# A selective scan in two passes over batch pairs, with the next stage's work placed between its steps

## What was changed

The scan is done in two passes: batches 0 and 1, then batches 2 and 3. A step is 128x512, and there are 64 of them. The softplus is done in four chunks of 512; one stands ahead of the scan, three between steps of the first pass. The delta broadcast has three banks instead of two tiles of two banks, the delta*u broadcast two instead of one. The first batch's feed-forward, its layernorm (one half of 128 rows at a time) and its first six pieces stand between steps of the second pass, by the positions in FIRST_ORDER; so do the outputs of the first pass, the product of Wv and Wo, and the splits of the weights, whose subtractions are now on GpSimd. Relu moves from VectorE to ScalarE. Wo, Wk and Wv are loaded ahead of the scan.

```diff
-SOFT = [(0, slice(0, 512)), (0, slice(512, 1024)), (1, slice(0, 1024))]
-SPLIT = [(0, 0), (1, 0), (0, 1), (1, 1), (2, 0), (2, 1)]
-NSUM_LAG = 4
+HALF = T // 2
+STEPS = 2 * ST
+CHUNKS = [(et, hf) for hf in range(2) for et in range(2)]
+NSUM_LAG = 5
 HC = 4
 HB = 3
-def by_pool(t):
-    return t % 4 == 3
-def pool_tiles(t):
...
+FIRST_ORDER = {
+    "pe": [("B", 1, 9.6), ("C", 1, 9.7), ("chunk", 1, -1.9), ("chunk", 2, 10.6), ("chunk", 3, 21.2),
+           *[("G", g, 32.6 + .9 * g) for g in range(4)],
+           ("yT", 0, 35.6), ("yT", 1, 36.1), ("piece", 0, 37.7), ("piece", 1, 39.2), ("f_xqT", 0, 40.3), ("f_up", 0, 41.7), ("f_up", 1, 44.6),
+           ("piece_T", 0, 46.6), ("f_hT", 0, 47.6), ("f_down", 0, 48.7), ("piece_T", 1, 49.2), ("f_hT", 1, 50.7), ("f_down", 1, 51.8),
+           ("c_lnT", 0, 52.6), ("piece", 2, 53.7), ("c_lnT", 1, 55.6), ("piece", 3, 56.7), ("piece_T", 2, 57.5), ("piece_T", 3, 58.9),
+           ("piece", 4, 60), ("piece", 5, 61.5), ("piece_T", 4, 63.6), ("piece_T", 5, 65.9), ("yT", 2, 65.6), ("yT", 3, 65.8)],
+    "act": [("abs", 1, -0.6), ("expm", 1, 0.4), ("onep", 1, 1.4), ("ln", 1, 2.4), ("relu", 1, 2.6),
...
+            ("y_out", 0, 18.6), ("y_gate", 0, 20.4), ("y_out", 1, 34.6), ("y_gate", 1, 34.7), ("y_out", 2, 50.6), ("y_gate", 2, 50.8),
+            ("x1", 0, 36.4), ("f_stat", 0, 36.5), ("x1", 1, 37.4), ("f_norm", 0, 38.3), ("f_quant", 0, 39.2), ("piece", 0, 40.2),
+            ("f_xqT", 0, 40.8), ("piece", 1, 41.6), ("f_peak", 0, 44.4), ("f_scale", 0, 45.5), ("f_scale2", 0, 45.6), ("f_round", 0, 46.5),
+            ("piece_T", 0, 47.1), ("f_hT", 0, 48.1), ("f_peak", 1, 47.4), ("f_scale", 1, 48.5), ("f_scale2", 1, 48.6), ("f_down", 0, 49.3),
+            ("f_round", 1, 49.5), ("piece_T", 1, 49.9), ("c_stat", 0, 50.3), ("f_hT", 1, 51.2), ("c_xn", 0, 51.6), ("f_down", 1, 52.4),
+            ("c_stat", 1, 53.2), ("c_lnT", 0, 53.6), ("c_xn", 1, 54.5), ("piece", 2, 56.2), ("c_lnT", 1, 56.5), ("piece_T", 2, 58.1),
+            ("piece", 3, 58.6), ("piece_T", 3, 59.4), ("piece", 4, 61.7), ("piece", 5, 63.3), ("piece_T", 4, 65.5), ("piece_T", 5, 66.3),
+            ("y_out", 3, 65.3), ("y_gate", 3, 65.4), ("x1", 2, 66.2), ("x1", 3, 66.4)],
+    "pool": [*[("wk_lo", g, 29.6 + .8 * g) for g in range(4)], *[("wq_lo", k, 40.3 + 1.1 * k) for k in range(4)],
...
+    for n in range(STEPS):
+        for name, ahead in (("broadcast", 2.5), ("exp", 1.5), ("dbu", 1.05), ("scan", 0), ("hc", -0.9)):
+            yield before_heads(n - ahead), name, n
+        if n >= STEPS - NSUM_LAG:
+            yield before_heads(n + 1.7), "nsum", n
+        if by_pool(n):
+            yield before_heads(n - 2.45), "ucopy", n
...
     after = AFTER.get(engine, {})
-    for _, name, k in sorted(((t + after.get(name, 0), name, k) for t, name, k in plan() if name in mine), key=lambda e: e[0]):
+    first = {(name, k): before_heads(pos) for name, k, pos in FIRST_ORDER[engine]}
+    events = [(t + after.get(name, 0), name, k) for t, name, k in plan() if name in mine and (name, k) not in first]
+    for _, name, k in sorted(events + [(t, name, k) for (name, k), t in first.items()], key=lambda e: e[0]):
         mine[name](k)
...
-        Bs, Cs = bcz[:, 0:T], bcz[:, T:2 * T]
+        Bs = [bcz[:, T * hf:T * hf + HALF] for hf in range(2)]
+        Cs = [bcz[:, T * hf + HALF:T * hf + T] for hf in range(2)]
         sz = bcz[:, 2 * T:4 * T].rearrange("p (i l) -> p i l", i=NT)
-        XD = rA[:, 0:4096].rearrange("p (s t) -> p s t", s=4)
-        XU = rA[:, 4096:8192].rearrange("p (s t) -> p s t", s=4)
+        XD = [rA[:, 4096 * hf:4096 * hf + 2048].rearrange("p (s t) -> p s t", s=4) for hf in range(2)]
+        XU = [rA[:, 4096 * hf + 2048:4096 * hf + 4096].rearrange("p (s t) -> p s t", s=4) for hf in range(2)]
         ctxTr = work[:, 0:T]
         selr = work[:, T:2 * T].rearrange("p (j m) -> p j m", j=8)
...
+        dab, dex, dln = [work[:, 2048 + 512 * i:2560 + 512 * i] for i in range(3)]
+        wdt = work[:, 3584:4096].rearrange("p (k e) -> p k e", k=2)
+        dBu = [work[:, 4096 + HALF * i:4096 + HALF * (i + 1)] for i in range(2)]
+        hb = [work[:, 5120 + HALF * i:5120 + HALF * (i + 1)] for i in range(HB)]
+        hC = [work[:, 6656 + HALF * i:6656 + HALF * (i + 1)] for i in range(HC)]
+        ucopy = work[:, 8704:9216]
...
+        dA = [ps[:, bank, :] for bank in range(3)]
+        UBC_BANK = (3, 4)
+        YT_BANK = (6, 7, 2, 3)
+        Y_BANK = 5
+        PRE, POST = ps[:, 6, :], ps[:, 7, :]
...
-            sp.wait_ge(s["wq_done"], 5)
-            sp.dma_start(Wqr, d["Wq"]).then_inc(s["ld_wq"], 16)
-            sp.wait_ge(s["dlo_done"], 12)
+            sp.dma_start(G[:, :, :].rearrange("p h o -> p (h o)"), d["Wo"]).then_inc(s["ld_wo"], 16)
+            sp.wait_ge(s["conv_done"], 4)
             sp.dma_start(Wkr, d["Wk"]).then_inc(s["ld_wk"], 16)
-            sp.wait_ge(s["hc_done"], ST + 1)
-            sp.dma_start(Gf, d["Wo"]).then_inc(s["ld_wo"], 16)
-            sp.wait_ge(s["yT_done"], 2 * B)
-            sp.dma_start(stage[:, 4096:6144], d["WvT"]).then_inc(s["ld_wv"], 16)
+            sp.wait_ge(s["sel_ready"], 1)
+            sp.wait_ge(s["ctx_split"], 2)
+            sp.dma_start(work[:, 0:2048], d["WvT"]).then_inc(s["ld_wv"], 16)
+            sp.wait_ge(s["wq_done"], 1 + QUANT // 3)
+            sp.dma_start(stage[:, 0:4096], d["Wq"]).then_inc(s["ld_wq"], 16)
             sp.wait_ge(s["x2_done"], NT)
...
+            def chunk(c):
+                et, hf = CHUNKS[c]
+                if c >= 1:
+                    pe.wait_ge(s["dlo_done"], 4 * c)
+                if c == 2:
+                    pe.wait_ge(s["u_done"], 4)
+                    pe.wait_ge(s["bc_evac"], 4)
+                from_u(PRE, wdt[:, :, et * P:et * P + P], hf).then_inc(s["pre_done"], 1)
...
+            def nsum(n):
+                group, jj = divmod(n, JT)
+                pe.wait_ge(s["hc_done"], n + 1)
+                if jj == 0 and group >= 1:
+                    pe.wait_ge(s["yevac"], group)
+                pe.matmul(ps[:, Y_BANK, :], nwin[:, P - CH - CH * jj:2 * P - CH - CH * jj], hC[n % HC],
+                          start=(jj == 0), stop=(jj == JT - 1)).then_inc(s["nsum_done"], 1)
...
-            for t in range(ST):
...
-                for hf in range(2):
-                    last = pe.matmul(ps[:, UBC_BANK + hf, :], sel[:, j, :], XU[:, g, 512 * hf:512 * hf + 512],
-                                     start=True, stop=True)
-                last.then_inc(s["ubc_done"], 1)
...
-                if t >= 2:
-                    pe.wait_ge(s["scan_done"], t - 1)
-                for hf in range(2):
-                    last = pe.matmul(ps[:, DELTA_BANK[t % 2] + hf, :], sel[:, j, :], XD[:, g, 512 * hf:512 * hf + 512],
-                                     start=True, stop=True)
-                last.then_inc(s["dbc_done"], 1)
...
+            def broadcast(n):
+                hf, t = divmod(n, ST)
...
+                if n >= 2:
+                    if by_pool(n - 2):
+                        pe.wait_ge(s["ucopied"], pool_steps(n - 1))
...
+                pe.matmul(ps[:, UBC_BANK[n % 2], :], sel[:, j, :], XU[hf][:, g, :], start=True, stop=True).then_inc(s["ubc_done"], 1)
+                if n >= NSUM_LAG:
+                    nsum(n - NSUM_LAG)
+                if n >= 3:
+                    pe.wait_ge(s["scan_done"], n - 2)
+                pe.matmul(dA[n % 3], sel[:, j, :], XD[hf][:, g, :], start=True, stop=True).then_inc(s["dbc_done"], 1)
...
+            def soft_relu(c):
+                act.wait_ge(s["dabs"], c + 1)
+                act.activation(PRE, PRE, ACT.Relu, bias=ec[:, CHUNKS[c][0], 1:2]).then_inc(s["drelu"], 1)
...
+            def decay(n):
+                act.wait_ge(s["dbc_done"], n + 1)
+                act.activation(past_first(dA[n % 3]), past_first(dA[n % 3]), ACT.Exp,
+                               scale=nacol[:, n % ST:n % ST + 1]).then_inc(s["exp_done"], 1)
...
-            for t in range(ST):
-                act.wait_ge(s["dbc_done"], t + 1)
-                act.activation(past_first(dA[t % 2]), past_first(dA[t % 2]), ACT.Exp,
-                               scale=nacol[:, t:t + 1]).then_inc(s["exp_done"], 1)
-                if t + 1 < ST and by_pool(t + 1):
...
-                dve.tensor_tensor(dBu[t % 2], both_banks(UBC_BANK), Bs, ALU.mult).then_inc(s["dbu_done"], 1)
...
-            dbu(0)
-            for t in range(ST):
-                if t + 1 < ST and not by_pool(t + 1):
-                    dbu(t + 1)
-                if t == JT + NSUM_LAG - 1:
...
+            def dbu(n):
+                if by_pool(n):
+                    return
+                hf = n // ST
+                dve.wait_ge(s["ubc_done"], n + 1)
+                if n >= 2:
+                    dve.wait_ge(s["scan_done"], n - 1)
+                if n % ST == 0:
+                    dve.wait_ge(s["bc_evac"], 2 * hf + 1)
...
+            def scan(n):
+                dve.wait_ge(s["exp_done"], n + 1)
```

(130 more changed lines are left out.)

552 lines of the change are left out of this document (241 added, 311 removed).

## The computation

```python
u = silu(conv(in_proj_w @ ctx) + conv_b);  B_, C_, dt = split(x_proj_w @ u)
delta = softplus(dt_proj_w @ dt + dt_proj_b)              # 256 channels, 16 states each
for t in range(256):                                      # for each batch
    state = state * exp(delta_t * A) + (delta_t * u_t) * B_t
    y_t = sum_over_states(state * C_t)
x = x + tanh(g0) * ((y + D * u) * silu(layernorm(x)))
x = x + tanh(g1) * bitlinear(gelu(gelu(bitlinear(layernorm(x), w1))), w2)
q, k, v = rmsnorm(ln(x) @ Wq), rmsnorm(ctx @ Wk), ctx @ Wv   # ln: layernorm
x = x + tanh(g2) * (softmax(q @ k.T * scale) @ v) @ Wo    # 16 heads
x = x + tanh(g3) * moe(layernorm(x))                      # 8 experts, 2 of them chosen, and a shared one
```

## The kernel as it stood

| what | before |
|---|---|
| median of three executions | 697.12 us (695.99 to 697.93) |
| profiled execution, its time | 698.05 us |
| its span | 696.3 us |
| busy in the span: PE / DVE / ACT / POOL | 88% / 72% / 48% / 57% |
| mean granted TensorE clock | 0.954 |
| first scan operation starts (L1022) | 44.87 us |
| first product of scores starts (L553) | 228.3 us |

### One profiled run, no edit

One profiled execution on the slowest core, in us unless ns is written; L12 is line 12 of the kernel. 1 busy time (PEld: TensorE's weight loads), 2 busy tenths in 40 slices (PEclk: granted clock), 3 DMA queues, 4 the chain that ended last, 5 costly groups with the idle time before them and its releaser, 6 DMA issues.

```text
span 696.3 us, 9082 instructions
## 1 busy us (share of the span) xinstructions
PE 611.0 (88%) x2900; PEld 457.0 (66%) x2900; DVE 502.6 (72%) x999; ACT 336.0 (48%) x642; POOL 394.0 (57%) x336
## 2 busy tenths in 40 slices
PE   5968776887467699989999899999999899999996
PEld 3534333443244488867878678788888667787785
DVE  4699988896977777868998689966876574344323
ACT  2863375534441754468444784355444553333331
POOL 1027799997126767867678676687855222222222
PEclk9967899999696999999999999999999999999999
DMA  9000000041300000000000000200000201110001
GB/s 318 20 1 0 0 0 1 7 174 52 130 0 1 0 1 1 2 0 2 1 1 0 1 1 1 92 0 1 1 1 0 67 24 46 46 47 24 1 0 61
DMA packets 8062, 19.66 MB, mean 28 GB/s; under 512 B 1416, under 2 KB 4872, under 8 KB 7248
## 3 DMA queue, kind: packets, MB, share of 16 engines
q1 hardware_dynamic: 7936, 18.73, 7.9%
q0 software_dynamic: 80, 0.36, 0.2%
HBM read 18.04 MB, written 1.05 MB: 27 GB/s over the span
## 4 chain that ended last, share of the span: by engine, by line
PE 46%; DVE 24%; issue 6%; ACT 3%; POOL 1%; POOLq 0%; DVEq 0%; ACTq 0%
PE ps L348 16%; PE ps L666 6%; PE ps L553 6%; PE ps L576 5%; PE ps L585 5%; DVE hs L1172 3%; PE ps L543 2%; PE ps L563 2%; DVE work L1022 2%; DVE rr L1148 2%; PE ps L652 1%; DVE stage L1166 1%; ACT work L830 1%; DVE stage L1164 1%; DVE G L1022 1%
## 5 line engine op out<-in xcount | busy, mean ns | idle before, releaser
L830 ACT ACTIVATE work<-ps,hs,rq 128x256 f32<-128x256 f32 x128 | 71.0, 559 | 101.2 <-DVE hs L1177 98.9
L1425 POOL TENSOR_TENSOR rK<-work,rK 128x512 fp32r<-128x512 f32 (+1 forms) x28 | 36.0, 1287 | 96.3 <-ACT rK L878 96.3
L348 PE MATMUL ps<-rA 128*128 128x512 f32 (+1 forms) x304 | 78.9, 393 | 1.1 <-DVE x L1193 1.1
L1394 POOL TENSOR_TENSOR work<-work 128x512 f32<-128x512 f32 x64 | 66.7, 1041 | 22.6 <-ACT work L823 22.0
L409 PE MATMUL ps<-work,nwin 128*128 128x512 f32 x128 | 66.8, 649 | 13.1 <-POOL work L1355 10.1
L1414 POOL TENSOR_TENSOR work<-work,hs 128x512 f32<-128x512 f32 x64 | 66.5, 1040 | 11.8 <-DVE hs L1182 11.8
L1172 DVE TENSOR_REDUCE hs<-ps 128x2 f32<-128x512 f32 x64 | 44.0, 688 | 38.7 <-PE ps L553 38.2
L1355 POOL TENSOR_TENSOR work<-work,bcz 128x1024 f32<-128x1024 f32 x21 | 51.5, 2460 | 34.8 <-DVE work L1022 34.7
L585 PE MATMUL ps<-G,work 128*128 128x256 f32 x256 | 67.1, 385 | 2.0 <-DVE work L1188 1.6
L553 PE MATMUL ps<-stage 128*128 128x256 f32 x256 | 66.4, 382 | 0.0
L576 PE MATMUL ps<-work,ctxn 128*128 128x256 f32 x256 | 66.4, 382 | 0.0
(11 more groups left out here) (220 smaller groups left out, 1385.5 us busy)
## 6 DMA issues: line engine op xcount, KB each, us to landing
bcz<-in_moe SPq DMA_DIRECT2D x14, 384.0 KB, 3.2
stage<-in_w SPq DMA_DIRECT2D x2, 1024.0 KB, 8.9
stage<-in_Wq SPq DMA_DIRECT2D x1, 2048.0 KB, 7.7
G<-in_Wo SPq DMA_DIRECT2D x1, 2048.0 KB, 8.8
x<-in_x SPq DMA_DIRECT2D x1, 1024.0 KB, 7.1
cstage<-in_Wk SPq DMA_DIRECT2D x1, 1024.0 KB, 9.8
stage<-in_WvT SPq DMA_DIRECT2D x1, 1024.0 KB, 4.8
out<-work SPq DMA_DIRECT2D x4, 256.0 KB, 2.2
```

What stands on the lines that cost most here:

```text
L348: last = pe.matmul(out, a, r, start=(n == 0), stop=(n == len(terms) - 1))
L830: act.activation(Pb[n % 4][:, qt, :], ps[:, n % 2, qt * S:qt * S + S], ACT.Exp, bias=hs[:, n % 4, 2 + qt:3 + qt], scale=rq[:, (n // GRP) % ...
L1394: pool.tensor_tensor(psq[p % 2], praw[p % 4], praw[p % 4], ALU.mult).then_inc(s["psq_done"], 1)
```

## Measured

The kernel now needs 2.0% more time.

The changed kernel takes 711.8 us (median of four, 711.42 to 712.14) where the kernel before took 697.5 in the same comparison: a ratio of 1.0203, 95% interval 1.0178 to 1.0229. It is slower by 14 us; 680 us were forecast. The profiled execution has a span of 709.8 us against 696.3.

A forecast was written before the change was run, and what follows sets the result against it. VectorE, then a dependent chain, was taken as the bound: 36 + 106 + 51 = 193 us, plus 12 stalls and 5 outputs, 210 against 228; less 1 to 2 given back, about 17 us saved: 680 us, 80% range 664 to 693.

The forecast's parts named there:

- the first scores' work at 210 us: End of the second pass: work for the first attention scores was to start at 210 us, against 228 before.
- First scan at 36 us: Start of the scan: with one softplus chunk of 512 ahead, the first scan was to start at 36 us, not 44.9.
- Half steps cost half plus a little: Scan in two passes: four half-size steps were to take about 6.65 us, 64 steps 106 us.
- 51 us of work added: VectorE's queue during the scan: softplus 16 us, tail work 39 less some 8 of weight splits, early outputs 4.
- The tail's work: Between scan and first scores: about 39 us of VectorE work up to 228 us, to move between scan steps.
- the 4 us for early outputs: VectorE's queue during the scan: outputs done early were to add 4 us.
- 17 us of gaps: Up to the first scores: 12 us of stalls from hops queued behind scan operations, 5 us for the last outputs.
- The way to slower that the prediction named: Second pass: chain hops waiting on four in-order queues, over 35 us of stalls, kernel about 703 us; slower: 0.11.
- 1 to 2 us given back in the first heads: First attention heads: crowding by the second batch's feed-forward was to cost 1 to 2 us.

## Afterwards

### Why the prediction was wrong

**The main cause.** VectorE sets the pace of the scan, and the change gives it 19.2 us more to do there, for which too little is saved elsewhere. With the scan in two passes of 128x512, and the feed-forward and pieces behind the scan as before, VectorE was busy in the scan for 129.3 us instead of 110.1, the scan took 141.3 us instead of 120.6, and the kernel 714.7 us against 698.5. By line, 9.0 us of it are the price of scans and products of half size; 6.1 are softplus that stood ahead of the scan before, and 6.8 outputs and updates of x that stood behind it (together 21.9, as instructions overlap). In exchange that scan started only 3.7 us earlier, and the stretch behind it, up to the first scores, got only 3.3 us shorter. Laying the chain between the steps won back 2.9 us of the 16.2. That VectorE's queue is what the time goes by was shown by taking 12.5 us of VectorE's work out of those passes (the softplus of the second one, which that kernel leaves out): the scan fell by 12.7 us, with VectorE's idle time unchanged.

**What failed at the root.** The prediction took the stretch between the scan and the first scores (the tail, 62.8 us before) for time that could largely be hidden between the scan's steps, although its own rows showed VectorE, which the scan keeps nearly saturated, busy there for 14 to 19 us in 20. From the first scan to the first scores VectorE was busy for 156.6 of 183.4 us: with the same work on VectorE, 26.8 us of idle time were all that an overlap could win. By its own terms (106 us of steps and 51 us of other work) the prediction gave VectorE 157 us, as much as before, and so rested on an earlier start and fewer gaps alone. VectorE got 166.7 us. The prediction did not price the two passes by themselves against the scan of before.

Its sum put the first scores' work at 210 us; they started at 231.6. Term by term:

- *First scan at 36 us.* It came at 42.3. Abs started at 27.9 us instead of the 25.9 of the kernel before, and VectorE waited 3.42 us for a broadcast that stood on TensorE behind the next softplus chunk. That is 6.3 us in all. Some 2 us of it are scatter between executions: in two other runs with the same instructions up to there the scan came at 40.2 and 40.4 us, with waits of 2.9 and 3.0 us.
- *Half steps cost half plus a little: 106 us for 64 steps; 51 us of work added.* VectorE was busy for 166.7 us instead of 157, 9.7 more. The scans and products took 111 us (64 of 1.211, 49 of 0.687), 5 more. The tail's work was read at 39 us from rows that begin at 180 us, but the scan had ended at 165.5: VectorE was busy in the whole tail for 46.5 us, of which the 4 us for early outputs cover only a part. And moved instructions got longer: in the second pass VectorE's instructions took some 13 us above the shortest instance of the same line, in the tail of before some 2.5. The rows that priced them came from a tail in which GpSimd was busy for 23.7 of 62.8 us; in the second pass it was busy for 73.1 of 102.3. With GpSimd's product with C cut to a quarter (the rest left out), VectorE's busy time in the second pass fell by 7.5 us and the kernel to 704.0 us. Against all this, a part of the 39 us, the start of the second batch's feed-forward, now stands behind the first scores; the shares were not separated further.
- *17 us of gaps: 12 for stalls, 5 for the last outputs.* They were 22.6 us: 6.1 and 10.5 in the passes, 6.0 behind the last scan. In those last 10.8 us GpSimd was busy throughout, 5.4 us of it with weight subtractions that the change moved to it. This is 5.6 us more. The way to slower that the prediction named, over 35 us of stalls while the chain's hops wait in their queues, did not come about: in the two passes VectorE was idle for 16.6 us against the 12 allowed. The kernel became slower by work.
- *1 to 2 us given back in the first heads.* It was 8.7 us (59.4 against 50.7 us for ten heads), 7 more. The second batch's feed-forward used to begin in the tail's gaps. Moved late in the kernel before, it alone cost 9.6 us (708.1 against 698.5). Moved early in the changed kernel it won nothing (711.1 against 711.8): the ten heads saved 4.1 us, but the second pass, where VectorE is full, took 7.9 us more of its work and grew by 6.6. So the loss lies less in the place chosen for it than in the gaps of the tail, which are gone. TensorE's granted clock in the ten heads fell too, from 0.97 to 0.91; with the scan in two passes and the feed-forward in its old place, two runs took 51.7 us for these heads at 0.97 and 51.8 at 0.93, which speaks against the clock as the larger part.

6.3 + 9.7 + 5.6 + 7 make 28.6 of the 31.8 us between 680 and 711.8; the other 3 were not traced further.

**What was right.** VectorE is the bound of the scan, and not of the tail: with the two passes but the chain behind them, 11.7 us of VectorE's work left the tail and it got only 3.3 us shorter (whether by the chain of dependent steps or by TensorE's granted clock, 0.63 there against 0.78, was not separated). Behind the tenth head the kernel did run as before (418.8 us against 417.3). But a chance of 0.85 for faster was far too high for a gain that had to come out of 26.8 us of idle time while the same engine was given more to do.

**What stays open.** The price of half scans and half products taking turns, some 8 us as estimated from the traces of the kernel before and of the changed one, was not run by itself: two half instructions issued together cost 2.4 us (699.8 against 697.4). A part of the turns' price is that a product starts some 0.1 us after the end of the scan ahead of it; by the code it waits for that scan's buffer, and a third buffer was not tried. A start without the 3.42 us wait and the four subtractions placed elsewhere were not tried either.

### What to carry to other kernels

Before overlapping a latency-bound stage with another, add up the busy time of the engine that both need, over both stages: with the same work on it, its idle time is the most that can be won, and where it sets the pace every instruction that the overlap adds to it is paid in full or nearly so (here 12.7 us of time for 12.5 us of work, and 6.6 for 7.9). Price the preparation by itself (here smaller steps in more passes), against the same stage before. Take the durations of moved work from a stretch in which the neighbours are as busy as where it will stand.

### What the runs showed of the hardware

VectorE's small operations between SBUF operands can be stretched to several times their length beside GpSimd's work: operations of 128x2 that take 0.15 to 0.17 us elsewhere in the changed kernel took up to 1.19 us in its second pass. From the timeline of the changed kernel (start us, us):

```profile
142.63 1.26 POOL L1417 TENSOR_TENSOR rA<-stage,rA 128x512 fp32r<-128x512 f32 x1
142.72 1.19 DVE L1124 TENSOR_SCALAR q<-q 128x2 f32<-128x2 f32 x1
143.85 1.03 POOL L1452 TENSOR_TENSOR work<-work 128x512 f32<-128x512 f32 x1
143.95 0.17 DVE L1128 RECIPROCAL q<-q 128x2 f32<-128x2 f32 x1
```

The second line ends as the GpSimd instruction that started just ahead of it ends; the reciprocal beside the next GpSimd instruction is not stretched. The scan and the product, which each read one operand from PSUM, kept 1.21 and 0.69 us with GpSimd's product with C at full and at a quarter. The Trainium skill, in "SBUF — State Buffer", section "Who interferes with whom", says that GpSimd and VectorE share a pair of ports, which one instruction holds as a lock, and that VectorE needs it with two inputs in SBUF or in a mode that uses both ports, which tensor_scalar is named as able to enter. These runs agree with that rule: the rounding of the feed-forward, a tensor_scalar of 128x1024, took 0.69 us between the heads, 1.64 between the scan's steps, and 0.83 there with GpSimd's product with C cut to a quarter.

Instructions of VectorE overlap at their ends where the second does not wait for the first: two half scans of 1.206 us, issued one behind the other in the kernel before, took 2.33 us, and 7.7 us of longer instruction times in sum came out as 2.4 us of the kernel's time. The Trainium skill, in "Perfetto Trace Analysis", section "Optimizing Scalar/DVE Operations", states a fixed overhead for each instruction, whose second half, the acknowledging of the write, overlaps with the next instruction; the traces agree in kind, with 1.21 us for half of a scan of 2.28 and 2.33 us for two of them. A product that the code makes wait for the scan directly ahead of it started some 0.1 us after that scan's end (98.85 us against an end at 98.74 in the changed kernel).
